# Down products of stage A's last row pair moved into the first FFN chunk; rows of that chunk normalised during the last search

### What is the reference?

```python
def layer_a(x, w_gate, w_up, w_down):            # I = 1376
    s = silu(x @ w_gate.T)
    s = zero_smallest(s, k=I // 2, by=abs(s))    # per row, exactly k entries
    return (s * (x @ w_up.T)) @ w_down.T

def ffn(x, gate, up, down):                      # I = 1792, 4-bit codes, scales per 128 rows
    return (silu(x @ deq(gate)) * (x @ deq(up))) @ deq(down)

x = x + layer_a(layernorm(x))
x = x + ffn(layernorm(x))
x = x + attention(layernorm(x))                  # 32 heads of 16
x = x + ffn(layernorm(x))
```

### What does the change do?

- The first chunk's block 9 (`BREAK`) is followed by the transposes, fills and down products of stage A's last pair; the U3 product of the next block waits until both rows have been added. Both output rows use bank 7.
- The statistics of tiles 4 to 6 are taken there too, those of tile 7 one block later; the rows are normalised in blocks 11 to 13 and turned in the drain of the chunk, as the other chunks do it.
- The first chunk's results are copied by ScalarE (`row_out`) and added by GpSimd (`add_rows`) in the second chunk, in place of four additions on VectorE (`ffn_added`).
- The rows of the first chunk are normalised after the first step of the last search, and turned ahead of the second row's down products in `pair_down`. One count of ScalarE and one step of VectorE go ahead of the first block; the last count is split over two blocks.

```diff
@@ -78,6 +78,7 @@
     LATE = FB - 4
+    BREAK = 9
     HD1 = HD + 1
@@ -313,7 +314,7 @@
         def ln_bank(i, j):
-            return {0: (3, 4, 5, 0), 1: (1, 2, 3, 4), 3: (0, 1, 2, 3)}.get(i, (4, 6, 5, 7))[j]
+            return {0: (3, 4, 5, 0), 3: (0, 1, 2, 3)}.get(i, (4, 6, 5, 7))[j]
@@ -322,7 +323,10 @@
         at = FREE + HB * CT
-        row_sum = [work[:, at + j * H:at + (j + 1) * H] for j in range(CH)]
+        row_sum = [xn] + 2 * [[work[:, at + j * H:at + (j + 1) * H] for j in range(CH)]]
+
+        def rows_of(f, c):
+            return CHUNKS * f + c - 1
@@ -548,6 +552,12 @@
+            def add_rows(e, tiles):
+                for j in tiles:
+                    t = CH * (e % 2) + j
+                    pool.wait_ge(sum_out, CH * e + j + 1)
+                    pool.tensor_tensor(x[:, t, :], x[:, t, :], row_sum[e][j], ALU.add).then_inc(rows_added, 1)
+
             st = attn_stage.rearrange("p (a n) -> p a n", a=HB)
@@ -564,6 +574,8 @@
             def attn_parts(n):
+                if n < 2:
+                    add_rows(0, ((0, 1), (2, 3))[n])
                 if n == 2:
@@ -659,11 +665,11 @@
-            def count(n, it):
+            def count(n, it, rows=range(2)):
...
                 act.wait_ge(cut_ready, LOOKS * n + it + 1)
-                for j in range(2):
+                for j in rows:
                     act.activation(scratch16[:, j, :], v_abs[n % 2][:, j, :], ACT.Sign, scale=-1.0, bias=cur[:, j:j + 1],
@@ -756,14 +762,16 @@
-            def row_out(c, j):
-                if c == 0:
+            def row_out(e, j):
+                if e == 1:
                     act.wait_ge(o_full, CH + j + 1)
-                    act.activation(row_sum[j], ps[:, o_bank(1, j), :], ACT.Copy, scale=1.0 / (CS * WS)).then_inc(sum_out, 1)
+                    act.activation(row_sum[e][j], ps[:, o_bank(1, j), :], ACT.Copy, scale=1.0 / (CS * WS))\
+                        .then_inc(sum_out, 1)
                 else:
-                    act.wait_ge(df_tile, CH * CHUNKS + j + 1)
-                    act.wait_ge(rows_added, j + 1)
-                    act.activation(row_sum[j], ps[:, j, :], ACT.Copy, scale=1.0 / (HS * WS)).then_inc(sum_out, 1)
+                    act.wait_ge(df_tile, CH * e + j + 1)
+                    if e == 2:
+                        act.wait_ge(rows_added, CH + j + 1)
+                    act.activation(row_sum[e][j], ps[:, j, :], ACT.Copy, scale=1.0 / (HS * WS)).then_inc(sum_out, 1)
@@ -774,18 +782,25 @@
                             evict(m0 + n, n % 2, k, n)
-                            if f == 1 and n < 2:
-                                row_out(c, 2 * n + k)
+                            if rows_of(f, c) >= 0 and n < 2:
+                                row_out(rows_of(f, c), 2 * n + k)
                     if n >= 1:
...
             norm(0, x_t[0])
-            ffn_chunk(0, 0, lambda n: count(PAIRS - 1, LOOKS - 2 + n) if n < 2 else None)
-            for j in range(2):
-                for g in range(GB):
-                    fill_h(g, (4, 6, 5)[g])
+            count(PAIRS - 1, LOOKS - 2)
+
+            def last_pair(n):
+                if n < 2:
+                    count(PAIRS - 1, LOOKS - 1, (n,))
+                if n == BREAK:
+                    for j in range(2):
+                        for g in range(GB):
+                            fill_h(g, (4, 6, 5)[g])
+
+            ffn_chunk(0, 0, last_pair)
             norm(1, x_t[0])
@@ -1142,6 +1157,8 @@
                     fill_x(t + 3)
+                else:
+                    ln_normed(0, range(CH))
                 for g in range(GB):
@@ -1151,8 +1168,9 @@
                 else:
-                    ln_normed(0, range(CH))
+                    ln_low(0, x_t)
                     down_added(t - 1, DO)
+                    step(n, LOOKS - 2)
@@ -1209,8 +1227,7 @@
                         if 3 <= n < 7:
-                            if f == 1:
-                                dve.wait_ge(rows_added, n - 2)
+                            dve.wait_ge(rows_added, CH * rows_of(f, c) + n - 2)
                             ln_stats(sel, following, range(n - 3, n - 2))
@@ -1245,34 +1259,28 @@
                     prune(TILES - 1)
-                if n == 9:
-                    ln_stats(sel, 1, range(2))
-                if n == 10:
-                    ln_variance(sel, 0, 2)
-                if 11 <= n < 11 + NEWTON:
-                    better_root(sel, 0, 2)
-                if n == FB:
-                    ln_normed(1, range(2))
+                if n == BREAK:
+                    for g in range(GB):
+                        fill_h(g, (4, 6, 5)[g])
+                    for g in range(GB):
+                        if g == GB - 1:
+                            down_added(TILES - 2, DO)
+                        fill_h(g, (4, 6, 5)[g])
+                    dve.wait_ge(da_added, TILES - 1)
+                    ln_stats(sel, 1, range(3))
+                    ln_rstd(sel, 0, 3)
+                    down_added(TILES - 1, DO)
+                if n == BREAK + 1:
+                    dve.wait_ge(da_added, TILES)
+                    ln_stats(sel, 1, range(3, 4))
+                    ln_variance(sel, 3, 4)
+                if BREAK + 1 <= n < BREAK + 1 + NEWTON:
+                    better_root(sel, 3, 4)
+                if n > BREAK + 1 and n < FB:
+                    ln_normed(1, {11: (0,), 12: (1,), 13: (2, 3)}[n])
             ffn_blocks(0, 0, last_pair)
-            for g in range(GB):
-                fill_h(g, (4, 6, 5)[g])
-            ffn_added(0, 0)
-            for g in range(GB):
-                fill_h(g, (4, 6, 5)[g])
-                if g == GB - 2:
-                    down_added(TILES - 2, DO)
-                    dve.wait_ge(da_added, TILES - 1)
-                    ln_stats(sel, 1, range(2, 3))
-            ln_rstd(sel, 2, 3)
-            ln_normed(1, range(2, 3))
-            ln_low(1, x_t, range(2))
-            down_added(TILES - 1, 0)
-            dve.wait_ge(da_added, TILES)
-            ln_stats(sel, 1, range(3, 4))
-            ln_rstd(sel, 3, 4)
-            ln_normed(1, range(3, 4))
-            ln_low(1, x_t, range(2, CH))
+            ln_low(1, x_t)
@@ -1543,14 +1551,12 @@
                     def first_rows(g):
-                        if g == GB - 1:
+                        if g == 0:
                             pe.wait_ge(ua_used, TILES)
-                            turn_rows(0, range(2))
-                        if g == GB:
-                            turn_rows(0, range(2, CH))
+                            turn_rows(0)
                     pair_down(n - 1, (0, 1, 2), TR, DO, "h", first_rows)
-            def ffn_chunk(f, c, drain=lambda k: None):
+            def ffn_chunk(f, c, drain, between=None):
                 m0 = CHUNKS * FB * f + FB * c
@@ -1577,10 +1583,8 @@
                     if j == 0:
-                        if ib == 0 and f == 1:
-                            pe.wait_ge(sum_out, CH * (c + 1))
-                        elif ib == 0 and c == 1:
-                            pe.wait_ge(df_added, CH)
+                        if ib == 0 and rows_of(f, c) >= 0:
+                            pe.wait_ge(sum_out, CH * (rows_of(f, c) + 1))
                         pe.wait_ge(hf_lo, m0 + ib + 1)
@@ -1623,8 +1627,10 @@
                         if 1 <= n <= FB if k < 2 else n < FB:
+                            if between is not None and n == BREAK + 1 and late == "U3":
+                                pe.wait_ge(da_added, TILES)
                             for_dve(n, late)
-                        if n >= 2:
+                        if n >= 2 and (between is None or n != BREAK + 1):
                             down(n - 2, k)
@@ -1632,6 +1638,8 @@
                             drain(k - 2)
+                    if n == BREAK and between is not None:
+                        between(down)
                 pe.wait_ge(dve_evicted, d0 + D_CHUNK)
@@ -1639,23 +1647,27 @@
-            def last_pair_turns(k):
-                if k == 0:
-                    pe.wait_ge(pruned, TILES - 1)
-                turn(PAIRS - 1, 0, k, (4, 6, 5)[k])
+            def last_pair_down(down):
+                pe.wait_ge(pruned, TILES - 1)
+                pe.wait_ge(act_evicted, 2 * (BREAK + 1))
+                turn(PAIRS - 1, 0, 0, 4)
+                for j in range(2):
+                    down(BREAK - 1, j)
+                pe.wait_ge(dve_evicted, dve_turn(BREAK, "U1") + 1)
+                turn(PAIRS - 1, 0, 1, 6)
+                turn(PAIRS - 1, 0, 2, 5)
+                pe.wait_ge(dve_evicted, dve_turn(BREAK, "G3") + 1)
+
+                def second_row(g):
+                    if g == 0:
+                        for j in range(2, CH):
+                            down(BREAK - 1, j)
+                        pe.wait_ge(da_added, TILES - 1)
+
+                pair_down(PAIRS - 1, (4, 6, 5), DO, DO, "h", second_row)
             pe.wait_ge(da_added, TILES - 3)
-            ffn_chunk(0, 0, last_pair_turns)
-
```

(23 more changed lines are left out.)

### What did one profiled run look like?

The page is one execution under the profiler, slowest core; times in us unless marked ns, Lnnn a source line. Parts: engine busy times, 40 slices in busy tenths (PEclk is TensorE's granted clock), DMA queues, the critical chain, the costliest instruction groups (busy, mean ns, idle before and its releaser), DMA issues.

```text
span 849.4 us, 11733 instructions
## 1 busy us (share of the span) xinstructions
PE 790.0 (93%) x4033; PEld 326.0 (38%) x4033; DVE 691.4 (81%) x1201; ACT 429.5 (51%) x588; POOL 441.5 (52%) x648
## 2 busy tenths in 40 slices
PE   3999999988999979999999999998999899999997
PEld 1554555543334534444433211111123344444443
DVE  5888655858999768898957699999998789878875
ACT  4795647366334224443202488786773544444442
POOL 0388878986663106856673966953902221223211
PEclk9999999999999989999999999999999999999999
DMA  9845544343210050000180102313533000000001
GB/s 364 248 136 155 167 131 120 102 123 71 62 43 1 1 222 1 0 1 1 30 115 5 32 21 56 65 34 41 57 27 30 1 1 0 1 26 25 0 1 50
DMA packets 49337, 54.54 MB, mean 64 GB/s; under 512 B 11660, under 2 KB 40316, under 8 KB 49276
## 3 DMA queue, kind: packets, MB, share of 16 engines
q1 hardware_dynamic: 41980, 47.86, 20.9%
q0 software_dynamic: 7296, 5.91, 4.4%
HBM read 41.02 MB, written 2.10 MB: 51 GB/s over the span
## 4 chain that ended last, share of the span: by engine, by line
PE 58%; DVE 27%; ACT 6%; issue 4%; POOL 4%; DMA 0%; DVEq 0%; ACTq 0%
PE ps L1559 16%; DVE work L1324 13%; PE ps L1423 11%; PE ps L1425 11%; PE ps L1424 11%; ACT work L667 3%; PE ps L1721 2%; PE ps L1694 2%; DVE wa L1164 2%; DVE wa L1175 2%; DVE wa L910 1%; PE ps L1432 1%; POOL work L542 1%; POOL wa L563 1%; PE ps L1506 1%
## 5 line engine op out<-in xcount | busy, mean ns | idle before, releaser
L1559 PE MATMUL ps<-work,wf 128*128 128x512 f16 x896 | 233.2, 384 | 10.8 <-ACT wa L748 3.9
L542 POOL TENSOR_TENSOR work<-work 128x512 f16<-128x512 f32 x56 | 64.9, 1160 | 223.5 <-ACT work L757 223.5
L1324 DVE TENSOR_REDUCE work<-ps 128x1 f16<-128x512 f32 x256 | 159.4, 683 | 9.6 <-PE ps L1694 9.3
L810 ACT ACTIVATE wa<-ps 128x1024 f32<-128x1024 f32 x128 | 126.6, 1025 | 49.5 <-PE ps L1707 49.4
L1164 DVE SCALAR_TENSOR_TENSOR wa<-ps,work,wa 128x512 f32<-128x512 f32 x168 | 125.2, 745 | 23.4 <-PE ps L1559 16.5
L1175 DVE SCALAR_TENSOR_TENSOR wa<-ps,work,wa 128x512 f32<-128x512 f32 x168 | 125.4, 746 | 14.6 <-PE ps L1559 7.7
L1559 PEld LDWEIGHTS ps<-work,wf 128*128 128x128 f16 x896 | 85.6, 99 | 126.1 <-ACT wa L748 8.9
L748 ACT ACTIVATE wa<-ps,work 128x512 f32<-128x512 f32 x112 | 76.1, 680 | 100.0 <-PE ps L1559 100.0
L1423 PE MATMUL ps<-wa,work 128*128 128x512 f16 (+1 forms) x328 | 121.0, 369 | 4.8 <-DVE wa L910 3.6
L1424 PE MATMUL ps<-wa,work 128*128 128x512 f16 (+1 forms) x328 | 120.8, 368 | 0.0
L1425 PE MATMUL ps<-wa,work 128*128 128x512 f16 (+1 forms) x328 | 120.7, 368 | 0.0
(11 more groups left out here) (151 smaller groups left out, 1182.3 us busy)
## 6 DMA issues: line engine op xcount, KB each, us to landing
work<-in_gate_z SPq DMA_DIRECT2D x28, 128.0 KB, 2.9
work<-in_gate_w SPq DMA_DIRECT2D x28, 128.0 KB, 3.0
work<-in_up_z SPq DMA_DIRECT2D x28, 128.0 KB, 2.8
work<-in_up_w SPq DMA_DIRECT2D x28, 128.0 KB, 2.9
work<-in_down_z SPq DMA_DIRECT2D x28, 128.0 KB, 3.0
work<-in_down_w SPq DMA_DIRECT2D x28, 128.0 KB, 2.2
work<-in_down_s SPq DMA_DIRECT2D x28, 128.0 KB, 3.0
work<-in_qkvw SPq DMA_DIRECT2D x1, 3072.0 KB, 10.4
```

The lines of the kernel that those rows point to most:

```text
L542: pool.tensor_tensor(h_t[b][1], h_f[b], h_t[b][0], ALU.subtract).then_inc(hf_lo, 1)
L810: act.activation(probs[kb % PB][:, t % 2, :, :], ps[:, 3 + t % 2 * 2:5 + t % 2 * 2, :], ACT.Exp, scale=HD ** -0.5).then_inc(exp_done, 1)
L1324: dve.tensor_reduce(maxima[:, p % 2, at:at + 1], ps[:, r % 3, :], AX, ALU.max).then_inc(max_done, 1)
L1559: mm = pe.matmul(ps[:, bank, :], w[:, g, ib * P:(ib + 1) * P], x_in[part][:, g, :], start=part == 0, stop=part == 1)
```

### How long did it take before?

| | |
|---|---|
| median of 3 runs | 852.93 us (851.91 to 853.64) |
| profiled execution, its span | 851.32 us, 849.4 us |
| TensorE (PE) busy | 790.0 us (93%) |
| VectorE (DVE) busy | 691.4 us (81%) |
| ScalarE (ACT), GpSimd (POOL) busy | 429.5 us, 441.5 us |
| mean granted clock | 0.99 |
| chain that ended last | PE 58%, DVE 27%, ACT 6% |

### What did the forecast say?

TensorE was taken to run nearly without pause except at two seams. Savings of 7.5, 4.5 and 0.5 us, summed as 12.5, less 2.5 for the break, gave some 10 us: 842.8 us, between 839.5 and 847.

### Faster or slower?

New time over old: 0.9955, so close to no change.

The changed kernel takes 848.75 us (median of 6 runs, 847.34 to 849.16) against 852.42 us before (6 runs in the same comparison): ratio 0.9955, interval 0.9945 to 0.9965. That is 3.7 us saved where 10 were forecast, and outside the forecast range of 839.5 to 847. The profiled execution took 849.02 us, its span is 847.2 us, 2.2 us shorter than the span before.

The account below looks back on a forecast made before the run.

Parts of the forecast that it names:

- The sign: Whole kernel: faster by over 0.2% with chance 0.95, within 0.2% 0.02, slower 0.03.
- The seam between the two chunks: Last pair's down products to second chunk: TensorE's waits of 4.19 and 1.41 us go; 7.5 us saved in all.
- the break in the chunk: Inside the first chunk: banks drain, TensorE waits for copied transposes and both rows' additions; estimated cost 2.5 us.
- smaller savings: ScalarE count and VectorE step leave the first block, VectorE's four closing additions go to ScalarE and GpSimd: 0.5 us.
- the slow stretches: First 20 products after each seam: 7.10 us at clock 0.71 (second), 7.12 us at 0.72 (first), against 5.81 us.
- The seam ahead of the first chunk: Before the first chunk: 2.35 us idle, 0.9 us waits between transposes, 1.3 us slow clock; 4.5 us saved.
- The strongest way to the other side: Break stalls both engines 6 us each side, ScalarE's count delays first evictions: nothing left, 856 us; slower had chance 0.03.

Follow-up runs that it names:

- the second seam alone: The changed kernel with the seam ahead of the first chunk put back as before, keeping the break and the seam between the chunks: 846.85 us, ratio 0.9934.
- The first part of the change alone: The kernel before with only the change's lines for the seam ahead of the first chunk: 851.52 us, ratio 0.9986.

### Why was the prediction wrong?

**The sign was right, the size was not.** 10 us were forecast, 5 from each seam, and 3.7 came.

**The seam between the two chunks: right in mechanism, and in size as a whole.** It was put at 7.5 us (5.6 us of idle TensorE, 1.3 us of slow clock, 0.6 us of transposes) less 2.5 us for the break in the chunk. After the change both waits are gone and the chunk's first 20 products take 5.81 us instead of 7.10. The break costs waits of 0.91, 0.43 and 0.63 us and a slower refill of the banks. With the rows of the first chunk normalised and turned where they were before, and only this half of the change in place, the kernel took 846.85 us against 852.3: 5.45 us saved where 5.0 were forecast, or a little more, since a part of the 0.5 us of smaller savings (VectorE's closing additions moved to other engines) belongs here. The terms were not measured one by one. The granted clocks of 0.71 and 0.72 given for the slow stretches are those of 311 to 317 and 190 to 196 us; over the whole of the two stretches they were 0.74 and 0.76. The sum does not hang on them, since its 1.3 us of slow clock are the difference of 7.10 and 5.81.

**The seam ahead of the first chunk: the step that failed.** The forecast added up TensorE's idle and slow time there, 4.5 us, with most of the 0.5 us of smaller savings on top, and took all of it as time saved. That asked only whether gate and up products could start earlier. They did, by 3.1 us (187.76 against 190.85), and the lead grew to 4.1 us by the end of block 1. The first down product also needs GpSimd's low half of block 0's activation. The sum put the wait for it at nothing. But GpSimd does not start earlier: in its program nineteen pieces of the down weights, some 3.3 us each, stand ahead of the low half, though the kernel lets the first down product start once two of them are decoded. In the trace before, GpSimd ended them at 197.2 us and stood idle for 3.82 us; in the trace with the first seam as before it had 2.91 us. That slack was the most that this seam could gain, and only if GpSimd kept its times. It did not.

**The main cause of the missing time** is this wait: TensorE stood 4.39 us ahead of the first down product until GpSimd had decoded its nineteenth piece and then made the low half. With each low half put ahead of the piece that stood before it on GpSimd, the wait was 0.63 us and the changed kernel took 843.21 us instead of 848.75, which is 9.1 us less than 852.3, where 10 were forecast. Of these the first seam gives 846.85 - 843.21 = 3.6 us, still under the 4.5 to 5 that it was put at; where the rest went was not tried. The same reordering in the kernel before gave 851.79 against 852.3 us, with an interval that holds 1, so the order costs time only once the chunk starts early.

**Why the wait was so long.** TensorE's lead of 4.14 us is only 0.3 us more than GpSimd's slack of 3.82. The rest of the wait is there because GpSimd ended the nineteenth piece 3.5 us later than before (199.99 against 196.49 for its last instruction).

1.7 us of this were there already at the eighteenth piece (194.87 against 193.19), and already at the first, over 60 us earlier. There GpSimd waits for a transfer, in this order in the kernel before, in the changed one, and in the kernel before with GpSimd's order changed behind the eighteenth piece only:

```profile
129.34 0.72 POOL L525 TENSOR_TENSOR work<-work 128x256 int32<-128x256 int32 x1 [4.15 <-DMA work<-in_down_s]
131.16 0.73 POOL L529 TENSOR_TENSOR work<-work 128x256 int32<-128x256 int32 x1 [4.83 <-DMA work<-in_down_s]
131.16 0.73 POOL L525 TENSOR_TENSOR work<-work 128x256 int32<-128x256 int32 x1 [4.35 <-DMA work<-in_down_s]
```

The third has the delay without any part of the change, so these 1.7 us lie in how the traces differ from each other, and the change need not be their cause.

The other 1.8 us arose inside the nineteenth: one instruction took 1.83 us instead of 0.41 while VectorE ran the search's mask (L947, 198.00 to 199.64), which the change had brought forward into that piece, and one took 1.19 us instead of 0.73 beside VectorE's product of gate and up sums (L1199, from 195.41). What these two cost in device time no run shows by itself.

**Why more was lost than the lead.** In the profiled execution the search step MAX8 came 1.2 us later than before, and the full change was 1.9 us slower by the medians than the second seam alone. Two things add to the wait; no run takes them apart:

- The wait let TensorE's clock fall to 0.50 (1.2 GHz); the next fourteen products took 5.85 us (201.82 to 207.67), where fourteen take 3.0 at full clock.
- In TensorE's program the gate and up products stand behind the down product, so they waited too, and VectorE, which needs them, stood idle for 3.75 + 1.29 + 0.33 = 5.37 us. Its search makes it the engine with the most to do there: with the low halves first it was busy for 18.9 of the 20 us from 190 to 210.

The first part of the change alone, without the break, shows the same: TensorE came 5.5 us earlier, GpSimd ended its nineteenth piece 3.8 us later than before (2.7 us of it at the eighteenth already), TensorE waited 6.12 us for it, and the kernel took 851.52 us, 0.8 us less than before.

**The strongest way to the other side** had been put as a stall of a full block (6 us) on each side of the break, and a wait of the first chunk at its first evictions (the copies out of the banks), because ScalarE's count now stands ahead of them. Neither came: the waits at the break are under 1 us each, and ahead of the first chunk TensorE waited 0.42 us for ScalarE's first eviction. The new wait was at a third place.

The Trainium skill names the mechanism behind the long instruction: in "SBUF — State Buffer", section "SBUF: two separate sides", VectorE and GpSimd share one pair of ports as an exclusive lock, held for the whole instruction, and a VectorE operation with two inputs in SBUF competes for it with a GpSimd one that reads SBUF. The mask's two inputs lie in SBUF, GpSimd's instruction reads SBUF, and that instruction, 0.41 us long elsewhere, ended at 199.91, just behind the mask's end at 199.64, so the trace agrees. The Trainium skill's "TensorE: Matmul & The Clock Gate", section "Part 1: The HAM clock gate", says that TensorE's clock is set by how busy it has recently been; the fall to 0.50 in the 4.39 us wait agrees.

### What carries over to other kernels?

When work is moved earlier, look on every engine that feeds it for the first row in which that engine waits: the idle time there (here 3.82 us on GpSimd) bounds the gain, however much idle time the bottleneck engine shows. The bound holds only if that engine keeps its times, so look also at what the moved work will run beside: here the mask came forward onto GpSimd's last piece and lengthened one of its instructions by 1.4 us. An off-path engine's program order is part of the change: what the earlier work needs first has to stand ahead of bulk work such as decoding. And time the halves of a change alone, since here the median of one half (846.85 us) was 1.9 us under that of the whole (848.75 us).

### What did the runs show of the hardware?

- A GpSimd instruction of 0.41 us took 1.83 us when VectorE's mask of 128x1376 elements (1.64 us there) started 0.08 us ahead of it. In the kernel before, in both kernels with the low half moved, and in each seam alone, a GpSimd instruction of that kind took 1.62 to 1.63 us beside the mask. There another GpSimd instruction was already running when the mask began, and the mask took 2.06 to 2.15 us instead of 1.64: either engine can be the one that loses time. VectorE's additions of a 128x512 PSUM bank in the chunk left GpSimd's instructions at their usual length.
- A wait of 4.39 us and one of 6.12 us were both enough for TensorE's granted clock to fall to 0.50. It came back about 6 us after the work resumed in the first case and about 3 us in the second.
- The timing upstream of the change differs from trace to trace, and there is one trace for each kernel: the eighteenth piece's last instruction started on GpSimd at 193.19 us before, at 194.34 in that kernel with the low half moved, at 194.87 with the change, at 194.44 with the change and the low half moved, at 194.62 with the second seam alone and at 195.88 with the first alone. The first piece, which waits for a transfer, already shows it: it started at 129.34 us before and at 130.83 to 132.18 in the five others.
